# Attention and experts on eight cores: keys of two head groups of the first half by way of DRAM, one chunk's stacks in the other PSUM pool, bf16 tables as data, and another plan of the orders

**Profiler page.** How to read it: one execution, slowest core, us unless ns; L and a number is a source line. 1 busy time by engine, 2 the same in 40 slices (tenths; PEclk the granted TensorE clock), 3 DMA queues, 4 the chain that set the end, 5 groups by cost and what they waited for, 6 DMA issues and landing times.

```text
span 109.9 us, 3575 instructions; the slowest of 8 cores (108.9 to 109.9 us)
## 1 busy us (share of the span) xinstructions
PE 101.6 (92%) x1487; PEld 63.0 (57%) x1487; DVE 79.9 (73%) x163; ACT 74.0 (67%) x183; POOL 17.0 (15%) x52
## 2 busy tenths in 40 slices
PE   4999899977989899999999999999999999889991
PEld 3778685755554554453354434454657546779990
DVE  5546884699999899599999798584423364488791
ACT  0414398865796978697998798799679885542600
POOL 7575910000201010100010001000212000040000
DMA  3681700431332000000000000000000000000002
GB/s 66 156 245 32 257 13 0 143 102 53 97 121 80 0 0 0 6 0 6 0 6 0 0 6 3 0 0 6 0 6 0 3 0 6 0 0 24 6 3 72
DMA packets 2921, 4.17 MB, mean 38 GB/s; under 512 B 280, under 2 KB 2456, under 8 KB 2904
## 3 DMA queue, kind: packets, MB, share of 16 engines
q1 hardware_dynamic: 2328, 3.10, 9.8%
q10 hardware_dynamic: 576, 0.84, 2.4%
HBM read 2.88 MB, written 1.05 MB: 36 GB/s over the span
## 4 chain that ended last, share of the span: by engine, by line
PE 71%; DVE 13%; DMA 6%; ACT 4%; issue 3%; SPq 1%; DVEq 0%; ACTq 0%
PE ps L1269 19%; PE ps L1246 12%; PE ps L1200 8%; DMA x_sb<-x 6%; PE ps L1328 6%; DVE low_top L957 5%; PE ps L1348 3%; DVE top_p L957 3%; PE ps L1131 2%; PE ps L1283 2%; PE ps L1210 2%; PE ps L1254 2%; PE ps L1099 2%; ACT prob L840 2%; DVE part L942 1%
## 5 line engine op out<-in xcount | busy, mean ns | idle before, releaser
L840 ACT ACTIVATE prob<-ps 128x512 f32<-128x512 f32 (+3 forms) x96 | 42.4, 490 | 8.0 <-PE ps L1254 4.8
L957 DVE TENSOR_REDUCE top_p<-ps 128x2 f32<-128x1024 f32 (+1 forms) x32 | 33.6, 1086 | 5.7 <-PE ps L1210 4.0
L1269 PE MATMUL ps<-prob,v_all 128*9 128x256 f32 (+3 forms) x384 | 24.1, 328 | 0.1
L1200 PE MATMUL ps<-rows_k,rows_q 64*128 64x512 bf16 (+1 forms) x96 | 16.8, 346 | 1.5 <-DVE top_p L957 0.6
L1246 PE MATMUL ps<-rows_m,rows_k 64*128 64x256 bf16 (+3 forms) x192 | 16.2, 246 | 0.8 <-ACT prob L840 0.4
L957 DVE TENSOR_REDUCE low_top<-ps 128x2 f32<-128x512 f32 (+1 forms) x16 | 14.8, 954 | 2.9 <-PE ps L1210 2.8
L1246 PEld LDWEIGHTS ps<-rows_m,rows_k 64*128 64x128 bf16 x192 | 6.2, 94 | 14.4 <-ACT prob L840 11.9
L744 POOL CAST tops<-low_top 128x8 bf16<-128x8 f32 x8 | 1.8, 220 | 59.7 <-DVE low_top L964 36.0
L1070 PE MATMUL ps<-still 128*128 128x256 bf16 x57 | 9.6, 333 | 1.5 <-DVE still L896 1.5
L1269 PEld LDWEIGHTS ps<-prob,v_all 128*9 128x9 f32 x384 | 5.9, 88 | 7.5 <-issue 2.8
L811 ACT ACTIVATE rows_k<-ps,early_f 128x256 bf16<-128x256 f32 (+1 forms) x12 | 6.1, 542 | 3.8 <-PE ps L1131 3.6
(11 more groups left out here) (100 smaller groups left out, 144.4 us busy)
## 6 DMA issues: line engine op xcount, KB each, us to landing
expert_f<-experts SPq DMA_DIRECT2D x1, 768.0 KB, 5.2
rows_k<-stacked_k SPq DMA_DIRECT2D x4, 192.0 KB
later_f<-later ACTq DMA_DIRECT2D x1, 559.5 KB, 7.3
stacked_k<-part SPq DMA_DIRECT2D x1, 384.0 KB, 3.0
stacked_k<-part SPq DMA_DIRECT2D x1, 256.0 KB, 3.0
out<-y SPq DMA_DIRECT2D x4, 64.0 KB, 1.6
early_f<-early SPq DMA_DIRECT2D x1, 209.5 KB, 3.6
x_sb<-x ACTq DMA_DIRECT2D x2, 64.0 KB, 3.2
```

What stands on the lines that cost most here:

```text
L840: a_.activation(prob[:, i % NB, 2 * r:2 * r + 2, 0:cols], ps[:, (PLACE["load", i] + r) % RING, 0:2 * cols].rearrange("p (s t) -> p s t", s ...
L957: v.tensor_reduce(to, ps[:, bank:bank + 2, 0:keys], AX.X, ALU.max, negate=not c).then_inc(done["max"], 1)
L1200: last = mm(ps[:, b, 0:keys], rows_q[rows, c, s, u, P * t:P * t + P], rows_k[rows, a, s, u, 0:keys], start=True, stop=not diagonal, skip_g ...
L1269: last = mm(ps[32 * g:32 * g + VCOLS, BANK_V, q0:q0 + cols], v_all[:, j, u * GH + g, :], prob[:, i % NB, g, 0:cols], start=(j == 0), stop= ...
```

**Old kernel.**

| what | value |
| --- | --- |
| median of 3 runs | 111.97 us (111.88 to 112.24) |
| the profiled execution | 111.74 us, its span 109.9 us on the slowest core |
| PE (TensorE matmul) busy | 101.6 us, 92% of the span |
| DVE (VectorE) busy | 79.9 us, 73% |
| ACT (ScalarE) busy | 74.0 us, 67% |
| POOL (GpSimd) busy | 17.0 us, 15% |

**Reference program.**

```
# x: (4, 1024, 128) f32, 16 heads of 8, causal; 8 experts of 64
h = layernorm(x)
q, k, v = h @ Wq.T + bq, h @ Wk.T + bk, h @ Wv.T + bv
a = softmax(where(causal, q @ k.T / sqrt(8), -9e15)) @ v
x = x + a @ Wo.T + bo
h = layernorm(x); logits = h @ gate_w.T
for e in range(8):                       # argmax expert, weighted by sigmoid(top logit)
    xs = h * (sigmoid(max(logits)) * (argmax(logits) == e))
    x = x + ((xs @ w_up[e].T) * silu(xs @ w_gate[e].T)) @ w_down[e].T
```

**Change tried.** Keys' rows of the first half are made by stack and ScalarE for groups 0 and 1 only; groups 2 and 3 of chunks 0 and 1 take their keys by way of DRAM, as all groups of the second half do, and their queries by a `q_stack` of 256 columns each. The stacks of chunk 1 take a pair of banks of the four-bank pool and not two of the ring. The tables `ident_b`, `other_b`, `cover`, `late` and `never` arrive as bf16 bits inside `later` and are used where they land; the casts of `const_b` on GpSimd are gone, and `later` has 730 columns where it had 1,119. GpSimd fills `rows_k` of the two groups with ones at the start. Dead branches (`shut`, narrow pieces) are gone. The plan's durations, priorities, and weight for a change of matmul shape (`STAY`) are other numbers.

```diff
+BY_DMA = 2
...
-LATER = {"pick": P, "shade": P, "w_v": DIM, "w_o": DIM, "b_o": DIM, "b_v": 1, "gate": EXPERTS,
-         "ramp": QT * EXPERTS, "mine_of": 4, "open": Q, "cover": 2 * P, "late": P, "never": 2}
+LATER = {"w_v": DIM, "w_o": DIM, "b_o": DIM, "b_v": 1, "gate": EXPERTS, "ramp": QT * EXPERTS}
+
+TABLE = {"ident_b": P, "other_b": P, "cover": 2 * P, "late": P, "never": 2}
+LATER["table"] = sum(TABLE.values()) // 2
...
-        for u in range(GROUPS if a == 0 else 0):
+        for u in range(BY_DMA if a == 0 else 0):
...
+    for c, u in [(0, u) for u in range(BY_DMA, GROUPS)] + [(1, u) for u in range(GROUPS)]:
...
+    add(("dma_rows", 0), "sp", 0.1, [("lo", 1)], None, 0)
+    add(("dma_rows", 1), "sp", 0.1, [("lo", 2), ("dma_rows", 0)], None, 0)
...
-    add(("const_b", 0), "pool", 1.05, [("later", 0), ("early", 0)], None, -8)
...
+STACKS = (("ring", "act"), ("pair", "act"), ("ring", "act"))
+SWITCH = 0.105
...
-STAY = -3.81
+STAY = 28.45
...
+            for a, chunks in ((0, (0, 1)), (1, (2,))):
+                for c in chunks:
+                    _, _, _, keys, _, of, _ = chunk(c)
+                    for i, made in enumerate(("hi_k", "mid", "lo")):
+                        after(sp, made, c)
+                        for first, end, step in BLOCKS["k", i]:
+                            to = stacked_k[a, first:end:step, :, keys].rearrange("n p t -> p n t")
+                            sp.dma_start(to, part[:, a, i, None, of].to_broadcast(to.shape)).then_inc(k_out[a], 16)
+                sp.wait_ge(blank_set[a], 1)
+                sp.wait_ge(k_out[a], 16 * PARTS * len(chunks))
+                groups = slice(0 if a else BY_DMA, GROUPS)
+                for r in range(2):
+                    for s in range(2):
+                        rows = slice(64 * r + 32 * s, 64 * r + 32 * s + 32)
+                        sp.dma_start(rows_k[64 * r:64 * r + ROWS, a, s, groups, :],
+                                     stacked_k[a, :, rows, :].rearrange("n (d u) t -> n d u t", u=GROUPS)[:, :, groups, :]
+                                     ).then_inc(k_in[a], 16)
...
+            for s in range(2):
+                last = g.memset(rows_k[:, 0, s, BY_DMA:, :].rearrange("p u t -> p (u t)").bitcast(FP32), TWO_ONES)
+            last.then_inc(blank_set[0], 1)
...
             def have_rows(c, u, a, last_key):
 
-                if c:
-                    after(pe, "q_rows_2", u)
+                if c or u >= BY_DMA:
+                    after(pe, "q_rows_2", c, u)
                 else:
                     for chunk_ in range(1 + (last_key > 2 * P)):
                         after(pe, "q_rows", chunk_, u)
-                if a:
-                    pe.wait_ge(k_in, 64)
+                if a or u >= BY_DMA:
+                    pe.wait_ge(k_in[a], 64)
```

More of the change, by code:

```diff
@@ L103, in group @@
 def group(name):
-    if name[0] in ("load", "exp", "values", "shut"):
+    if name[0] in ("load", "exp", "values"):
         return name[0], SLOTS[name[1]][0]
@@ L141 @@
[L141 to L150, removed]
@@ L156 @@
[L156 to L160, removed]
@@ L166 @@
[L166 to L169, removed]
-    ('masks', 1, 1): -7.15, ('up', 1, 1): 39, ('feed', 1, 1, 0): -1.53, ('bend', 1, 1, 0): 10.5,
-    ('fed', 1, 1, 0): -31.89, ('hidden', 1, 1, 0): 5.54, ('down', 1, 1, 0): 25.27, ('feed', 1, 1, 1): -3.79,
@@ new lines @@
+    ('q_rows', 0, 1): -18.23, ('stats', 1): 28.18, ('root', 1): 36.87, ('norm', 1): 27.65, ('turn_x', 1): 8.41,
+    ('xn_t', 1): -35.75, ('keys', 1): 23.9, ('hi_k', 1): -40.5, ('hi_q', 1): -9.59, ('rest_k', 1): 9.39,
+    ('rest_q', 1): -25.46, ('mid', 1): -3.95, ('lo', 1): -5.52, ('values_in', 1): 32.94, ('v', 1): -4.57,
+    ('stack', 1, 0): -32.33, ('k_rows', 1, 0): 11.85, ('q_rows', 1, 0): -5.7, ('stack', 1, 1): -9.69,
+    ('k_rows', 1, 1): 4.35, ('q_rows', 1, 1): 29.28, ('stats', 2): -35.25, ('root', 2): -16.48, ('norm', 2): -2.82,
@@ new lines @@
+    ('turn_x', 2): -21.88, ('xn_t', 2): -10.29, ('keys', 2): -15.74, ('hi_k', 2): 31.31, ('hi_q', 2): 2.93,
+    ('rest_k', 2): 18.54, ('rest_q', 2): -23.77, ('mid', 2): 27.9, ('lo', 2): 2.11, ('values_in', 2): 4.9,
[3 rows of a table added]
+    ('q_rows_2', 1, 3): -19.06, ('dma_rows', 0): -27.51, ('dma_rows', 1): 4.03, ('bias', 0): 7.6,
+    ('bias_in', 0): 26.47, ('xb', 0): -29.89, ('sel', 0): 15.93, ('piece', 0): -15.03, ('split', 0): 12.89,
+    ('top', 0): -7.91, ('qm', 0): 3.22, ('load', 0): -23.79, ('exp', 0): 23.66, ('values', 0): 9.51,
@@ new lines @@
+    ('gather', 0): -27.62, ('piece', 1): -12.57, ('split', 1): -29.4, ('top', 1): -12.48, ('qm', 1): -37.01,
+    ('load', 1): -24.74, ('exp', 1): 4.57, ('values', 1): -0.06, ('gather', 1): 10.94, ('piece', 2): -22.48,
+    ('split', 2): 0.16, ('top', 2): -61.81, ('qm', 2): -11.96, ('load', 2): -0.2, ('exp', 2): 15.16,
+    ('values', 2): 20.29, ('gather', 2): -15.65, ('piece', 3): -0.38, ('split', 3): -37.36, ('top', 3): 9.52,
+    ('qm', 3): -35.88, ('load', 3): 8.08, ('exp', 3): 10.46, ('values', 3): -0.83, ('gather', 3): 18.37,
@@ new lines @@
+    ('piece', 4): -0.45, ('low', 4): 0.94, ('split', 4): -13.97, ('top', 4): 4.52, ('qm', 4): -10,
+    ('load', 4): -41.68, ('exp', 4): 6.66, ('values', 4): 2.92, ('gather', 4): 11.48, ('piece', 5): 1.72,
+    ('low', 5): -7, ('split', 5): -10.73, ('top', 5): -33.69, ('qm', 5): -27.36, ('load', 5): -13.14,
+    ('exp', 5): -37.35, ('values', 5): 10.64, ('gather', 5): -16.72, ('piece', 6): 3.85, ('low', 6): -2.18,
+    ('split', 6): 8.92, ('top', 6): -16.66, ('qm', 6): -3.16, ('load', 6): -33.53, ('exp', 6): 9.38,
@@ new lines @@
+    ('values', 6): -1.63, ('gather', 6): -14.79, ('piece', 7): 8.52, ('low', 7): 40.41, ('split', 7): 28.61,
+    ('top', 7): -14.74, ('qm', 7): 34, ('load', 7): -16.75, ('exp', 7): 5.42, ('values', 7): 11.79,
+    ('gather', 7): -12.07, ('weigh0', 0, 0): 9.83, ('attn0', 0, 0): 42.83, ('weigh', 0, 0): 4.28,
+    ('attn', 0, 0): -9.8, ('turn_a', 0, 0): 12.93, ('attn_t', 0, 0): -7.77, ('input', 0, 0): -2.57,
+    ('project', 0, 0): 12.14, ('x1', 0, 0): -14.71, ('x1_out', 0, 0): -7.07, ('root_h', 0, 0): 41.51,
@@ new lines @@
+    ('turn_h', 0, 0): -19.89, ('h_t', 0, 0): 26.42, ('route', 0, 0): -19.05, ('best', 0, 0): -1.68,
+    ('tanh', 0, 0): 8.1, ('hit', 0, 0): 32.72, ('weight', 0, 0): -5.11, ('even', 0, 0): 7.05, ('w_out', 0, 0): 6.99,
+    ('gate', 0, 0): 6.4, ('masks', 0, 0): 5.73, ('up', 0, 0): 51.31, ('feed', 0, 0, 0): -0.39,
+    ('bend', 0, 0, 0): 47.05, ('fed', 0, 0, 0): -11.66, ('hidden', 0, 0, 0): -12.19, ('down', 0, 0, 0): 7.15,
+    ('y', 0, 0): 18.4, ('weigh0', 0, 1): 9.25, ('attn0', 0, 1): 27.77, ('weigh', 0, 1): 11.71,
@@ new lines @@
+    ('attn', 0, 1): -23.03, ('turn_a', 0, 1): -10.71, ('attn_t', 0, 1): -46.89, ('input', 0, 1): 9.95,
+    ('project', 0, 1): 26.38, ('x1', 0, 1): -1.44, ('x1_out', 0, 1): 14.19, ('root_h', 0, 1): -10.6,
+    ('turn_h', 0, 1): -11.83, ('h_t', 0, 1): 25.07, ('route', 0, 1): -5.49, ('best', 0, 1): 26.64,
+    ('tanh', 0, 1): 32.4, ('hit', 0, 1): 8.21, ('weight', 0, 1): -26.85, ('even', 0, 1): -10.78,
+    ('w_out', 0, 1): 4.51, ('gate', 0, 1): 13.73, ('masks', 0, 1): 20.11, ('up', 0, 1): 23.76,
@@ new lines @@
+    ('feed', 0, 1, 0): 28.26, ('bend', 0, 1, 0): 35.39, ('fed', 0, 1, 0): 18.34, ('hidden', 0, 1, 0): -23.58,
+    ('down', 0, 1, 0): 3.87, ('y', 0, 1): 4.31, ('weigh0', 1, 0): 30.42, ('attn0', 1, 0): -20.54,
+    ('weigh', 1, 0): 7.18, ('attn', 1, 0): 32.94, ('turn_a', 1, 0): -10.8, ('attn_t', 1, 0): 6.63,
+    ('input', 1, 0): 15.02, ('project', 1, 0): 6.66, ('x1', 1, 0): -24.59, ('x1_out', 1, 0): 25.81,
+    ('root_h', 1, 0): 16.11, ('turn_h', 1, 0): 14.35, ('h_t', 1, 0): 22.05, ('route', 1, 0): -2.53,
@@ new lines @@
+    ('best', 1, 0): 9.81, ('tanh', 1, 0): -24.11, ('hit', 1, 0): -15.34, ('weight', 1, 0): 37.46,
+    ('even', 1, 0): 8.64, ('w_out', 1, 0): 28.54, ('gate', 1, 0): -19.53, ('masks', 1, 0): -13.41,
+    ('up', 1, 0): -16.33, ('feed', 1, 0, 0): 10.09, ('bend', 1, 0, 0): 1.39, ('fed', 1, 0, 0): -27.96,
+    ('hidden', 1, 0, 0): -24.06, ('down', 1, 0, 0): -48.6, ('feed', 1, 0, 1): -24.48, ('bend', 1, 0, 1): -11.83,
+    ('fed', 1, 0, 1): -7.49, ('hidden', 1, 0, 1): -31.48, ('down', 1, 0, 1): -14.57, ('y', 1, 0): -17.16,
@@ new lines @@
+    ('weigh0', 1, 1): 18.55, ('attn0', 1, 1): 15.86, ('weigh', 1, 1): -35.62, ('attn', 1, 1): -31.26,
+    ('turn_a', 1, 1): -21.06, ('attn_t', 1, 1): 4.56, ('input', 1, 1): -2.27, ('project', 1, 1): -35.83,
+    ('x1', 1, 1): 16.65, ('x1_out', 1, 1): -41.08, ('root_h', 1, 1): 10.35, ('turn_h', 1, 1): -5.74,
+    ('h_t', 1, 1): -21.36, ('route', 1, 1): -19.04, ('best', 1, 1): -2.19, ('tanh', 1, 1): 14.55,
+    ('hit', 1, 1): 15.96, ('weight', 1, 1): -21.67, ('even', 1, 1): 0.47, ('w_out', 1, 1): -34.01,
@@ L255 @@
[L255 to L259 removed]
+    ('stats', 0): 0.25, ('root', 0): 0.38, ('norm', 0): 3.12, ('turn_x', 0): -1.74, ('xn_t', 0): 2.16,
@@ new lines @@
```

(140 more changed lines are left out.)

370 lines of the change are left out of this document (114 added, 256 removed), and 3 rows, old and new, of the table FIRST.

**Outcome.** Change in run time: -2.9%.

The changed kernel runs at 0.9705 of the kernel before (95% interval 0.9674 to 0.9736): 3.3 us less than 111.97 us, so about 108.7 us. The ratio comes from the executions in which no core was late; the median of all five was 110.27 us. Its span fell from 109.6 to 105.8 us.

A forecast was written before the change was run, and what follows sets the result against it. TensorE was taken to bound the kernel from about 35 us, ScalarE and VectorE alternately before. Matmuls 1.4, input 0.25 and ScalarE 0.3, less 0.4 for transfers and fill, gave about 1.5 us: 110.4 us, range 109.0 to 112.0.

The forecast's parts named there:

- matmuls 1.4: TensorE's stacks: four full ones removed, two query stacks added, 1.72 us less, of which 1.4 us reach the end.
- input 0.25: Load at the chain's start: input 194 KB smaller, estimated at 0.5 us, of which half may show, 0.25 us.
- ScalarE 0.3: Stack evictions on ScalarE: about 3.1 us less, so stacks wait less for it, a gain of 0.3 us.
- added transfers and fill -0.4: Eight more DRAM writes and reads ahead of the second half's, and a GpSimd fill before the first statistics: 0.4 us lost.
- a risk, that it might open gaps: New order, strongly weighted against changing shape, opens gaps elsewhere; part of the slower case of 112.8 us, slower given 0.16.
- the other side: Second half's keys land 1.5 to 2 us later, TensorE stalls near 32 us, gaps open: 112.8 us; slower given 0.16.

**Why the prediction had the direction right and the size wrong.**

I forecast 110.4 us, 1.6 us faster, and about 108.7 us (3.3 us faster, ratio 0.9705) came out.

**The main cause of the gain is the new order of the steps, which I took to be worth nothing.** With the kernel before's matmul work, its evictions and its transfers all restored, and only the new order kept (with one chunk's stacks in the four-bank pool, and the tables), the kernel ran at 0.9822 (0.9798 to 0.9845) of the kernel before: 2.0 us of the 3.3. The other 1.3 us are the exchange of evictions and matmuls for transfers (0.9822 to 0.9705). The restored work stood in two steps where it had been spread over eight stacks, so the order's share is rather larger than smaller.

**The step that failed** was the sum's list of terms: matmuls 1.4, input 0.25, ScalarE 0.3, added transfers and fill -0.4, and no term for the order. I mentioned the order only as a risk, that it might open gaps. The opposite came: between 45 and 60 us TensorE was idle 0.55 of 15 us before and 0.02 afterwards, and its matmuls took less time. The material for a term was there. In the trace before, matmuls start about 0.05 us after the start of a pair of mask matmuls of their own tile shape (the first two rows, core 2), and 0.15 us after one of another shape (the last two):

```profile
68.94 0.22 PE L1254 MATMUL ps<-const_b 64*128 64x128 bf16 x2
69.00 0.38 PE L1200 MATMUL ps<-rows_k,rows_q 64*128 64x512 bf16 x2
...
69.30 0.22 PE L1210 MATMUL ps<-const_b 64*128 64x128 bf16 x2
69.45 0.33 PE L1290 MATMUL ps<-early_f,attn 128*128 128x128 f32 x1
```

By the tile shapes of the rows the order before has 144 changes and the new one 130; 14 fewer at 0.1 us are 1.4 us, an estimate from these rows.

**The net of the exchange was right by luck, its parts were not.** I had 1.4 + 0.3 - 0.4 = 1.3 us for matmuls, ScalarE and transfers, and 1.3 us were measured.
- Matmuls: I gave 1.4 us to the 1.7 us of removed stack matmuls, because TensorE is the limit later. Put back alone they moved the ratio from 0.9705 to 0.9718, which can't be told from no change: they lie ahead of a point where TensorE waits anyway. That a late stretch is bound by an engine says nothing of its work in an earlier stretch with other limits.
- ScalarE: I gave 0.3 us to its 3.1 us of removed evictions. Put back on top of the matmuls they cost 1.5 us (0.9718 to 0.9856), rather more than they had cost spread out. TensorE waits for rows that ScalarE evicts: between 20 and 25 us ScalarE is then busy 4.93 of 5 us, and TensorE 2.92 instead of 4.10.
- Transfers: I gave 0.4 us, for eight more writes and reads; they are ten, six writes and four reads. With matmuls and evictions put back, leaving the first half's transfers out saves that (0.9856 to 0.9822, intervals that overlap). In the changed kernel it saves 1.7 us (0.9705 to 0.9553), because they are what limits once the evictions are gone. The mechanism named for the other side, keys of the second half that come later and on which TensorE stalls, is real: their reads are issued 1.6 us later than before (27.45 and 25.86 us), and TensorE waits 0.2 to 2.6 us for them near 36 us, by core. It cost part of the gain and not all of it.
- Input and tables: I gave +0.25 us to 194 KB less in the load of the constants. In the old order the new tables alone made the kernel 0.35% slower (1.0035, 1.0012 to 1.0057).

**What in the order gains** is shown in part. With the old work in the new order TensorE has the matmuls of the kernel before, but is busy less with them: without the matmuls on zeros 90.0 to 90.2 us on the cores at full clock, against 91.6 to 92.1 before, some 1.7 of the 2.0 us. Between 35 and 80 us it is also idle 0.2 us instead of 1.1 (core 1), but the work put back in one place opens as much before 35 us. That the same matmuls take less time fits the 14 fewer changes of tile shape, which no run isolated in the new order itself. Two runs moved single steps of TensorE by one or two places. Twenty more changes in the changed kernel cost 4.2% (1.0124 against 0.9705), with 2.5 us more of busy matmuls; twenty fewer in the kernel before took 1.0 us of busy time away, opened 3.6 us of new waits for ScalarE's exp, and cost 2.0% (1.0203). So fewer changes gain only where they bring no new waits. One chunk's stacks in the other pool are worth 0.5 us by middle values, which is not settled. The page TensorEngine Tiling (Array Packing) of the Trainium skill, under Key Properties, says that changing the tiling mode drains TensorE. The traces fit that: matmuls of another shape start 0.15 us after the start of a mask pair, those of the same shape 0.05 us after it.

**What to carry to other kernels.**

When a change brings a new order of the same steps, give the order a term of its own in the sum, of either sign: here it was 2.0 us against 1.3 us for all work removed and added, and 16 moves of a step by at most two places cost 4.2%. A first size for it is the number of changes of tile shape in each order times what one costs in the trace before. Price removed work by the engine that others wait for in its own stretch, not by the engine that is the limit later. And when a delivery by DMA replaces work on an engine, look at what is queued behind it at the same issuing engine: here the added transfers made the second half's keys late, and leaving them out gave another 1.7 us.

**What the runs showed of the hardware.**

- Removal and addition don't add up. Without the removed matmuls and evictions, the extra transfers cost 1.5%; with them put back, 0.3%.
- The same matmuls can take less time in another order: 90.1 us of busy TensorE against 91.8, with 14 fewer changes of tile shape.
- A short idle stretch of TensorE can cost more than itself. On core 5 of the profiled execution of the changed kernel TensorE waited 2.36 us for the second half's keys, until 38.4 us. Busy time by stretch of that core (the column after POOL is the granted clock):

```profile
36.00:38.40 2.40, 0.04 (x5) 0.05 (x4) 0.92 (x1) 0.75 (x3) 0.00 (x0) 0.85 0.20 75
38.40:40.00 1.60, 1.60 (x22) 0.69 (x22) 0.73 (x1) 0.45 (x2) 0.00 (x0) 0.50 0.00 0
40.00:44.00 4.00, 4.00 (x52) 2.26 (x52) 1.90 (x4) 1.79 (x4) 0.23 (x2) 0.50 0.01 4
44.00:46.00 2.00, 2.00 (x31) 0.79 (x23) 2.00 (x2) 1.27 (x5) 0.23 (x1) 0.88 0.00 0
```

  The clock fell to the lower level (0.50, 1.2 of 2.4 GHz) while TensorE was idle and was back at full during the last stretch; the core's span was 110.2 us where that of core 2, which waited 1.1 us and kept 1.00, was 105.8. The page TensorE: Matmul & The Clock Gate of the Trainium skill, Part 1, has the clock throttled by default and released by activity; these rows agree. This is one execution, and the 3.3 us do not rest on it.
- SyncE takes about 0.7 us to issue each read of `rows_k` (L659, 0.69 to 0.88 us), 3.1 us for four, during which nothing else of its queue is issued.
